# A gated cross-attention block in hand-ordered slots: another order in each engine, a shorter fill, and the row scaling moved to ScalarE

### What is the reference?

```
q      = layernorm(x) @ W.T + b
logits = q @ ctx.T + (1 - mask) * (-1e9)
x      = x + tanh(g_xattn) * softmax(logits) @ ctx
x      = x + tanh(g_ffn) * layernorm(x) @ sign(w_ffn).T
```

### Which lines change?

1. ACT scales both halves of xs for all items from 2 on; POOL's half (L318) goes. DVE does items 0 and 1 as before.
2. The constant 1/16 moves from the scaled rows to their transposed copy: x_t is made with Identity and a bias tile in place of Copy. So shift = 1/16 - mean * rstd becomes bias1 = -mean * rstd, which POOL computes in one step for each half (two one-column instructions) in place of mr, a wait, and shift.
3. DVE's slot: both moments first, then logits, then y half 0, then x1_lo, then the residual sum, and the transposing of ctx_sq last.
4. ACT's slot: p_t, x_t, then ffn_scaled, x1_hi, exponentials, m_sb, and the two scalings.
5. POOL's slot: ve, rstd, c2, bias1, then y half 1 and the mask.
6. Fill: the centred W in fewer steps, half of it on ACT; the load of w_ffn moves from ACT's queue to SP's, behind x of item 3 and ahead of x of item 4; the mask of item 1 right behind that of item 0; the transposes of the sign weights move from ahead of slot 2 into it, behind the logits. Slots 2 and 3 have an order of their own on DVE, ACT and POOL. The copy xs_r starts with item 6 in place of 4. Idle transposes: 5, 0, 2 and 3 in place of 4, 2 and 2, and 2 more in slot 2.

PE's order in all slots but slot 2 is the same, and so is SP's.

```diff
             def scale_rows(t0, n):
-
-                act.wait_ge(shift1_done, t0 + n + 1)
+                act.wait_ge(bias1_done, t0 + n - 1)
                 act.wait_ge(x_loaded[n % N], landed(t0, n))
                 at_least(act, xt_psum, t0 + n - 3)
-                act.activation(xs[:, n % R, 0], x_in[:, n % N, 0], ACT.Identity,
-                               scale=rstd[:, norm1_at(n), 0, 0:1],
-                               bias=shift1[:, n % R, 0:1]).then_inc(xs0_done, 1)
+                for j, done in enumerate((xs0_done, xs1_done)):
+                    act.activation(xs[:, n % R, j], x_in[:, n % N, j], ACT.Identity,
+                                   scale=rstd[:, norm1_at(n), 0, j:j + 1],
+                                   bias=bias1[:, n % R, j:j + 1]).then_inc(done, 1)
...
-                act.activation(x_t[:, n % 2], xt_ps[:], ACT.Copy).then_inc(xt_done, 1)
+                act.activation(x_t[:, n % 2], xt_ps[:], ACT.Identity, bias=one[:]).then_inc(xt_done, 1)
...
             def slot(t0, r):
                 t = t0 + r
-                if exists(t0, r - 3):
-                    act.wait_ge(c2_done, t - 2)
-                    act.wait_ge(ffn_psum, t - 2)
-                    at_least(act, y_last_done, t - 4)
-                    act.activation(ffn_scaled[:, (r - 3) % 2], ffn_ps[T - 1][:, 0:D], ACT.Copy,
-                                   scale=c2[:, (r - 3) % R, T - 1:T]).then_inc(ffn_scaled_done, 1)
+                second = isinstance(t, int) and t == 2
+                third = isinstance(t, int) and t == 3
                 if exists(t0, r - 1):
                     transposed_p(t0, r - 1)
+                if second:
+                    high(t0, 0)
+                    act.wait_ge(wft_psum, 1)
+                    for i in range(C):
+                        ins = act.activation(wf_t[:, i], ffn_ps[i][:, 0:D], ACT.Copy)
+                    ins.then_inc(wft_ready, 1)
...
+                if second:
+                    scale_rows(t0, 4)
                 if exists(t0, r + 1):
                     transposed_x(t0, r + 1)
-                if exists(t0, r - 2):
-                    act.wait_ge(x1t_psum, t - 1)
-                    at_least(act, ffn_psum, t - 3)
-                    act.activation(x1_hi[:, r % 2], x1t_ps[:], ACT.Copy).then_inc(hi_done, 1)
+                if third:
+                    high(t0, 1)
+                if exists(t0, r - 3):
+                    scaled_ffn(t0, r - 3)
+                if exists(t0, r - 2) and not second and not third:
+                    high(t0, r - 2)
+                if third:
+                    scale_rows(t0, 5)
                 if exists(t0, r):
                     exps(t0, r)
...
-                if exists(t0, r + 3):
+                if exists(t0, r + 3) and not second:
                     scale_rows(t0, r + 3)
```

`first_sum` is y half 0, `low` is x1_lo, `last_sum` y half 1, `high` x1_hi, `scaled_ffn` ffn_scaled. POOL's steps and the fill:

```diff
-            def shift(n, k):
+            def bias(n):
                 i = norm1_at(n)
-                pool.tensor_tensor(mr1[:, n % R], st[:, i, 0, :, 1], rstd[:, i, 0], ALU.mult).then_inc(mr1_done, 1)
-                pool.wait_ge(mr1_done, k)
-                pool.tensor_tensor(shift1[:, n % R], one[:], mr1[:, n % R], ALU.subtract).then_inc(shift1_done, 1)
+                for j in range(T):
+                    ins = pool.tensor_scalar(bias1[:, n % R, j:j + 1], st[:, i, 0, j:j + 1, 1], -1.0,
+                                             rstd[:, i, 0, j:j + 1], ALU.mult, ALU.mult)
+                ins.then_inc(bias1_done, 1)
...
-            act.dma_start(wf_raw[:], w_ffn.rearrange("(c p) i -> p c i", c=C)).then_inc(wf_loaded, DMA)
             keys_step(0, 1)
+            act.wait_ge(wq_mean_done, C)
+            act.activation(wq_c[:, 1], wq_raw[:, 1], ACT.Identity, bias=row_mean[:, 1:2]).then_inc(wq_ready, 1)
...
-            pe.wait_ge(wf_ready, 1)
-            for i in range(C):
-                for o in range(C):
-                    ins = pe.transpose(ffn_ps[i][:, o * P:(o + 1) * P], wf_c[:, o, i * P:(i + 1) * P], ident[:])
-            ins.then_inc(wft_psum, 1)
+            m_step(1, 1, 4, 4, ffn_ps[1])
...
                 if late:
+
+                    pe.wait_ge(wf_ready, 1)
+                    for i in range(C):
+                        for o in range(C):
+                            ins = pe.transpose(ffn_ps[i][:, o * P:(o + 1) * P], wf_c[:, o, i * P:(i + 1) * P],
+                                               ident[:])
+                    ins.then_inc(wft_psum, 1)
                     pair_keys(t0, r + 2)
```

POOL ahead of the slots:

```diff
             norm1(0)
             norm1(1)
             pool.wait_ge(mask_loaded[0], DMA)
             negmask(0)
-            norm1(2)
-            pool.wait_ge(shift1_done, 3)
-            scale_last(2)
+            negmask(1)
+            norm1_scaled(2)
+            norm1_scaled(3)
+            pool.wait_ge(mask_loaded[1], DMA)
+            pool.wait_ge(logits_done, 1)
+            negmask(2)
+            norm1_scaled(4)
```

More of the change, by code:

```diff
@@ L257, in _ @@
             load_x(0, 3)
+            sp.dma_start(wf_raw[:], w_ffn.rearrange("(c p) i -> p c i", c=C)).then_inc(wf_loaded, DMA)
+            load_x(0, 4)
             load_mask(0, 2)
[L259 removed]
             def slot(t0, r):
@@ L339, in slot @@
                 kinds = slice(0 if exists(t0, r + 3) else 1, 2 if exists(t0, r - 2) else 1)
-                if exists(t0, r + 1):
-                    pool.wait_ge(mask_loaded[(r + 1) % N // 2], landed(t0, r + 1))
-                    at_least(pool, logits_done, t)
-                if exists(t0, r - 3):
[L344 to L350, removed]
+                late = isinstance(t, int) and t == 2
+                if late:
+                    mask_there(t0, r + 1)
                     negmask(r + 1)
+                    pool.wait_ge(gate_ready, 2)
                 if exists(t0, r + 3):
@@ L367, in slot @@
                 if exists(t0, r + 3):
[L368 to L372, removed]
+                    bias(r + 3)
+                if exists(t0, r + 1) and not late:
+                    mask_there(t0, r + 1)
+                if exists(t0, r - 3):
+                    last_sum(t0, r - 3)
+                if exists(t0, r + 1) and not late:
+                    negmask(r + 1)
+            pipeline(pool, slot, 2)
         @block.scalar
@@ L398, in transposed_half @@
                 act.wait_ge(xt_psum, n + 1)
-                act.activation(x_t[:, n, 0], xt_ps[:, 0], ACT.Copy).then_inc(xt_done, 1)
+                act.activation(x_t[:, n, 0], xt_ps[:, 0], ACT.Identity, bias=one[:]).then_inc(xt_done, 1)
             act.dma_start(wq_raw[:], wq_rows).then_inc(wq_loaded, DMA)
@@ L581, in residual1, with first_sum, stats2, low @@
                 ins.then_inc(x1_done, 1)
+            def first_sum(t0, n):
+                i = n % R
+                dve.wait_ge(ffn_psum, t0 + n + 1)
+                dve.wait_ge(c2_done, t0 + n + 1)
+                if exists(t0, n - R):
+                    dve.wait_ge(y_stored[i], landed(t0, n - R, R))
+                dve.scalar_tensor_tensor(out=y[:, i, 0], in0=ffn_ps[0][:, 0:D], scalar=c2[:, i, 0:1], in1=x1[:, i, 0],
+                                         op0=ALU.mult, op1=ALU.add).then_inc(y_done, 1)
+            def stats2(t0, n):
+                dve.wait_ge(x1_done, t0 + n + 1)
+                at_least(dve, ve_done, t0 + n + 2)
+                moments(x1, n % R, norm2_at(n), 1, stats2_done)
+            def low(t0, n):
+                dve.wait_ge(hi_done, t0 + n + 1)
+                dve.tensor_tensor(x1_lo[:, n % 2], x1t_ps[:], x1_hi[:, n % 2].bitcast(F32),
+                                  ALU.subtract).then_inc(lo_done, 1)
             logits_there(0)
```

133 lines of the change are left out of this document (64 added, 69 removed).

### What did one profiled run look like?

The page is one execution under the profiler, slowest core; times in us unless marked ns, Lnnn a source line. Parts: engine busy times, 40 slices in busy tenths (PEclk is TensorE's granted clock), DMA queues, the critical chain, the costliest instruction groups (busy, mean ns, idle before and its releaser), DMA issues.

```text
span 298.0 us, 9189 instructions
## 1 busy us (share of the span) xinstructions
PE 281.8 (95%) x2226; PEld 264.4 (89%) x2226; DVE 245.1 (82%) x752; ACT 221.1 (74%) x649; POOL 220.3 (74%) x529
## 2 busy tenths in 40 slices
PE   7969999999999999999999999999999999999993
PEld 6868989899889899899989998999999999989972
DVE  3776798898698988888889888888888898887683
ACT  3547877887777787788778777887787878778752
POOL 2683778777868877887787778777777787787653
PEclk9979999999999999999999999999999999999998
DMA  6916677778787777887878877787877786771112
GB/s 154 289 41 202 206 229 223 244 235 252 209 246 215 254 224 236 244 247 239 226 249 239 245 239 245 229 233 248 247 226 233 262 249 222 238 239 70 48 62 103
DMA packets 61057, 63.66 MB, mean 214 GB/s; under 512 B 23984, under 2 KB 37360, under 8 KB 61040
## 3 DMA queue, kind: packets, MB, share of 16 engines
q1 hardware_dynamic: 60192, 62.94, 68.6%
q10 hardware_dynamic: 848, 0.53, 0.8%
HBM read 31.98 MB, written 16.78 MB: 164 GB/s over the span
## 4 chain that ended last, share of the span: by engine, by line
PE 50%; POOL 15%; issue 13%; DVE 8%; SPq 6%; DMA 5%; ACT 1%; DVEq 1%; POOLq 1%; ACTq 0%
PE ffn_ps L805 14%; PE pv_ps L725 9%; PE l_ps L774 8%; POOL rstd L302 7%; PE ctx_ps L659 5%; PE x1t_ps L780 5%; DVE st L493 4%; DMA ctx_sq<-in_ctx_dram 4%; PE xt_ps L686 3%; PE pt_ps L716 3%; SPq L240 3%; POOL neg_mask L312 2%; POOL ve L298 1%; DMA x_in<-in_x_dram 1%; DVE x_lo L631 1%
## 5 line engine op out<-in xcount | busy, mean ns | idle before, releaser
L774 PE MATMUL l_ps<-m_sb,x_t 128*128 128x77 f32 x496 | 76.4, 256 | 0.0
L348 POOL TENSOR_TENSOR y<-ffn_scaled,x 128x256 f32<-128x256 f32 x64 | 46.6, 728 | 37.2 <-ACT ffn_scaled L465 30.2
L774 PEld LDWEIGHTS l_ps<-m_sb,x_t 128*128 128x128 f32 x496 | 73.7, 193 | 0.2 <-issue 0.2
L302 POOL TENSOR_TENSOR rstd<-ve,minus_half 128x4 f32<-128x4 f32 (+1 forms) x69 | 67.2, 974 | 5.4
L780 PE MATMUL x1t_ps<-ident,x 128*128 128x128 f32 x256 | 69.5, 275 | 0.0
L725 PE MATMUL pv_ps<-ctx_v,p_t 77*128 77x256 f32 x256 | 67.1, 384 | 0.5 <-ACT p_t L431 0.3
L381 ACT ACTIVATE xs<-x_in,shift,rstd 128x256 f32<-128x256 f32 x62 | 37.3, 601 | 37.1 <-POOL shift L309 36.2
L579 DVE SCALAR_TENSOR_TENSOR x<-pv_ps,recip,x_in 128x256 f32<-128x256 f32 x128 | 55.2, 473 | 0.0
L631 DVE TENSOR_TENSOR x_lo<-x1t_ps,x_hi 128x512 fp32r<-128x512 f32 x64 | 43.2, 675 | 10.0 <-ACT x_hi L476 9.6
L805 PE MATMUL ffn_ps<-wf_t,x_lo 128*128 128x256 f32 x256 | 43.6, 292 | 5.5 <-DVE x_lo L631 4.8
L805 PE MATMUL ffn_ps<-wf_t,x_hi 128*128 128x256 f32 x256 | 47.3, 307 | 1.3 <-ACT x_hi L476 1.3
(11 more groups left out here) (66 smaller groups left out, 437.4 us busy)
## 6 DMA issues: line engine op xcount, KB each, us to landing
x_in<-in_x_dram SPq DMA_DIRECT2D x64, 256.0 KB, 2.9
out_dram<-y SPq DMA_DIRECT2D x64, 256.0 KB, 2.7
xs_r<-xs SPq DMA_DIRECT2D x56, 256.0 KB, 2.3
ctx_v<-in_ctx_dram SPq DMA_DIRECT2D x32, 154.0 KB
mask_in<-in_mask_BxSxS_ik_dram SPq DMA_DIRECT2D x32, 154.0 KB, 3.4
ctx_sq<-in_ctx_dram SPq DMA_DIRECT2D x112, 40.0 KB, 2.3
wq_raw<-in_L_xattn_W_dram ACTq DMA_DIRECT2D x1, 256.0 KB, 4.4
wf_raw<-in_L_ffn_weight_dram ACTq DMA_DIRECT2D x1, 256.0 KB, 8.7
```

The source lines that it names most:

```text
L302: pool.tensor_tensor(rstd[:, i, kinds], ve[:, i, kinds], minus_half[:, kinds], ALU.pow).then_inc(rstd_done, 1)
L348: pool.tensor_tensor(y[:, i, T - 1], ffn_scaled[:, (r - 3) % 2], x1[:, i, T - 1], ALU.add).then_inc(y_last_done, 1)
L774: ins = pe.matmul(l_ps[:, j * K:(j + 1) * K], x_t[:, r % 2, c, j * P:(j + 1) * P], m_sb[:, c, r % R], start=(c == 0), stop=(c == C - 1))
```

### What were the times without the change?

| | |
|---|---|
| median of 3 runs | 300.28 us (298.22 to 302.97) |
| profiled execution, its own time | 300.07 us |
| its span, first to last instruction | 298.0 us |
| mean granted PE clock | 0.989 |

### Did it help?

| | median | profiled execution | its span | granted PE clock |
|---|---|---|---|---|
| before | 300.88 us (298.22 to 302.97) | 300.07 us | 298.0 us | 0.989 |
| after | 289.62 us (287.51 to 290.52) | 289.27 us | 287.1 us | 0.998 |

The account below looks back on a forecast made before the run. The prediction took PE's wait for the low part, made late by DVE's ctx_sq transposing in odd slots, to bound the loop. 300.07 - 8.5 (loop) - 3.5 (fill) - 0.3 (end) = 287.8 us, range 282 to 297.

Parts of the forecast that it names:

- what holds the loop: Loop: PE waits for x1_lo, late in odd slots behind DVE's ctx_sq transposing; 4.315 to 4.16 us a slot, 8.5 us gained.
- DVE's new order: Loop: transposing ctx_sq last lets x1_lo end at 3.1 to 3.2 us, 0.1 us ahead of its 3.27 deadline.
- SP as what is late next: Loop: SP's even slot of eight DMAs takes 5.19 us copy to copy, so two slots take 8.24 us, 4.12 each.
- 0.04 on top for landings far behind their median: Loop: us a slot added to 4.12 for late DMA landings, giving 4.16.
- ACT's new slot: Loop: ACT's steps with the second scaling sum to 3.82 us, under PE's 4.04; ACT busy near 90% of the span.
- POOL's ve: Loop: waits for DVE's moments of x, ending at about 1.5 us in the slot, so bias1 is ready at 3.5.
- The bias operand: Loop: the added bias operand of x_t on ACT costs 0.11 us.
- The rival that ACT becomes the bound: Loop: ACT's slot takes 4.61 us without overlap, so the kernel is slower at 312.8 us; chance 0.08.
- the fill: Before the loop: slot 2 starts near 16.4 us, lasts 6.0, slot 3 starts at 22.4; gain 3.5 us, bounds 1.5 to 4.8.
- the reason given for the clock: Fill, slot 2: PE's clock fell to 0.50 right behind 2.1 us of idling; without that, 2.4 GHz throughout was expected.
- the end: Behind the loop: nothing removed after the last item, but two late odd slots among the last eight are worth 0.3 us.

Follow-up runs that it names:

- Run 2: Kernel before with DVE's transposing of ctx_sq moved to the end of its odd slots, nothing else: 299.63 us, 0.997 of before.
- run 3: Kernel before with ACT scaling both halves of the rows from item 2 on, POOL none, every order as before: 326.62 us, 1.083 of before.
- run 5: Kernel before with DVE's transposing of ctx_sq last and POOL's y half 1 and mask last: 306.27 us, 1.016 of before.
- run 6: Kernel before with DVE's transposing last, POOL's y half 1 and mask last, and SP's store of y one place later: 289.58 us, 0.963 of before.
- run 7: Kernel before with POOL's y half 1 and mask last and SP's store one place later, DVE's old order: 296.16 us, 0.985 of before.
- run 9: Changed kernel with SP's context and mask loads moved from even to odd slots in the loop: 286.0 us, 0.947 of before.
- run 11: Changed kernel with context and mask loaded in SP's odd slots and the store of y one place later: 285.37 us, 0.950 of before.
- run 12: Changed kernel with the sign weights transposed ahead of slot 2 again, ACT's two copies moved likewise: 290.26 us, 0.962 of before.
- run 8: Kernel before with SP's store of y one place later, behind the next copy of xs_r, nothing else: 307.17 us, 1.024 of before.
- run 4: Kernel before with POOL's y half 1 and mask last, behind the shift and its scaling: 311.1 us, 1.037 of before.
- run 1: Changed kernel with DVE transposing ctx_sq ahead of x1_lo in odd slots again: 291.6 us, 0.969 of before.
- run 10: Changed kernel with SP's store of y one place later, nothing else: 289.41 us, 0.965 of before.

### Why the prediction held, and which step failed

**Failed, and made up for: what holds the loop.** "So the wait that ends last in the loop is the low part, and what makes it late is a step that nobody needs before the next slot." Run 2 moved that step alone and gained nothing. The prediction read the wait of PE rightly but did not ask what else returns once a slot: the "0.53" and the 36.2 us of ACT's waiting for the shift stood in the earlier trace rows, and POOL's chain in the earlier trace rows, and it used both only to cost the new order. The circle of 4.19 us would have capped DVE's new order if it had come alone. The sum came out because the change also cuts the circle, in a part (POOL's order) to which the prediction gave no gain. Shown: the circle (its shortest turn 4.18, 4.19 and 4.67 us in the kernel before and runs 2 and 3), that cutting it needs y half 1 early or a store that doesn't block (runs 5, 6), and that DVE's order pays 6.2 us only then (runs 2, 6, 7).

**Held: SP as what is late next.** 5.19 forecast, 5.20 measured (for nine DMAs with the store, where the prediction says eight; the sum goes by the measured time); PE's small waits for xs_r and DVE's for x appeared, and runs 9 and 11 moved the loop by relieving SP. The mean was 4.190 instead of 4.16. The later 40 slots, at 4.12, were better than the sum, and the first 15, at 4.377, far worse: the "0.04 on top for landings far behind their median" was the mis-sized term, by 55 x 0.03 = 1.7 us. The loop gave 6.9 us, not 8.5.

**Held: ACT's new slot.** The sum was 3.82 us a slot, under PE's 4.04. Two scalings in a row take 1.08, and p_t still waits for PE rather than the other way round, in 46 slots of the stretch. One reading was wrong on the safe side: POOL's ve does not wait for the moments of x in its own slot (the item that it serves had them a slot before) but for those of x1, so in the slot from 145.34 it begins at +0.87, not 1.5, and the two bias steps end at +2.93, not 3.5. The bias operand was taken at 0.11. In the groups of the changed kernel

```profile
L389 ACT ACTIVATE xs<-x_in,bias,rstd 128x256 f32<-128x256 f32 x124 | 67.1, 592 | 0.1
...
L446 ACT ACTIVATE x_t<-xt_ps,one 128x512 f32<-128x512 f32 x62 | 41.7, 673 | 0.4 <-PE xt_ps L731 0.4
```

x_t takes 673 ns with its bias tile, where the same shape took 582 ns in the kernel before: 91 ns. The trace agrees here with the 93 ns for a pointer operand in the Trainium skill, "ScalarE: Activation LUTs", "What ACT_TABLE_LOAD costs". ACT's share came to 86%, not near 90%. The rival that ACT becomes the bound did not come; run 3 shows that it was near in another form: the same scaling on ACT without the new orders costs 8%, and through the circle, not through ACT's busy time.

**Held, within a wide scatter: the fill.** Forecast 3.5 us, measured 4.3. Slot 2 came at 15.87, not 16.4, lasted 6.11, not 6.0, and the clock stayed at full rate. Its four scalings made slot 3 4.32 us long, 0.3 over a slot where 0.4 was set aside; by the milestones this is counted to the loop. But the 4.3 hold against one execution; against two others with the same old fill code it is 2.3 and 5.3. And the reason given for the clock ("without the idling") does not carry: the clock did not fall behind 1.26 us of idling in run 12, nor behind 2.21 us in run 8, while it fell behind 2.08 in the kernel before and 2.06 in run 2. What decides it is open.

**Off: the end.** 0.3 us less was forecast, 0.3 more was measured; the distances from slot 58 on are those of before but for 0.16 us in the last two, and 0.14 more come behind them.

By terms: -6.9, -4.3 and +0.3 make -10.9 us of span, where -8.5, -3.5 and -0.3 were forecast. That these nearly cancel is luck, as the loop's reason was wrong and the fill's term depends on what the clock did in one execution.

**Open.** Run 6's orders with the changed kernel's fill were not run; from 287.1 - 55 x (4.190 - 4.067) a span near 280 us is an estimate. Nor was the changed kernel with POOL's old order alone, which would put the circle back into it; that the change gains by cutting it rests on the runs from the other side. What makes slots 3 to 17 slow, and why the mean turn of the circle was 4.32 and not 4.19, is open too.

### What carries over to other kernels?

When no engine is full, look for a pair of engines that each wait for the other once a turn, write the instructions down in a circle and add them up: its length bounds the loop whatever is moved outside it, and work added inside it (0.5 us of scaling) comes out in full. In a queue that issues in order, as SP's does here, a store that waits for a late result holds every load and copy behind it, so ask for each reordering when the stored thing is ready. Such edits don't add: DVE's order was worth nothing, 1 or 6 us, the late store 5%, nothing or minus 2%, by what else bounded the slot.

### What was not expected of the hardware?

- With the same fill code and the same idling the clock falls in one execution and not in another. Ahead of slot 2 PE idled 2.08 us in the kernel before, 2.06 in run 2 and 2.21 in run 8. Behind it the granted clock was 0.50 from 19 to 22 us, 0.50 from 19 to 28 us, and 1.00 throughout; slot 2 lasted 7.47, 9.24 and 6.09 us. In runs 4 to 7, which idle a second time before that, it lasted 8.78, 7.40, 7.39 and 8.99. With the changed fill it was 6.10 to 6.12 in runs 1, 9, 10, 11 and the changed kernel. So up to 3 us of the scatter from kernel to kernel with the old fill is the clock's and not the edit's.
- Four issues of small loads on SP's queue take 1.86 us in the later loop and, early on, up to 3.10.
